# Edge attention stage: fp16 attribute parts made once, a scatter that sums four steps in PSUM, batched products

**Trace summary.** How to read it: one execution, slowest core, us unless ns; L and a number is a source line. 1 busy time by engine, 2 the same in 40 slices (tenths; PEclk the granted TensorE clock), 3 DMA queues, 4 the chain that set the end, 5 groups by cost and what they waited for, 6 DMA issues and landing times. The chain is left out here.

```text
span 2388.7 us, 45231 instructions
## 1 busy us (share of the span) xinstructions
PE 1884.4 (79%) x8943; PEld 1129.6 (47%) x8944; DVE 1393.7 (58%) x3768; ACT 936.4 (39%) x2303; POOL 550.8 (23%) x627
## 2 busy tenths in 40 slices
PE   4766666995996599798577999899898999765984
PEld 2444443553554355454344555555555555442553
DVE  8766775005203500177676888888888888753006
ACT  2155654000100100032016777778777777611000
POOL 1000000000000100000106555556555565410001
PEclk7556667997998799899798999999999999978997
DMA  2000001655104300322335666666666666585614
GB/s 87 4 1 0 0 0 55 197 157 182 54 21 126 115 22 29 102 88 66 98 118 155 183 177 175 176 173 179 180 176 180 172 182 176 155 283 154 204 51 141
DMA packets 227814, 286.32 MB, mean 120 GB/s; under 512 B 23848, under 2 KB 192112, under 8 KB 227763
## 3 DMA queue, kind: packets, MB, share of 16 engines
q1 hardware_dynamic: 186499, 147.61, 20.4%
q0 software_dynamic: 41280, 138.31, 19.6%
HBM read 224.80 MB, written 61.02 MB: 120 GB/s over the span
## 5 line engine op out<-in xcount | busy, mean ns | idle before, releaser
L1498 PE MATMUL edge_ps_d<-edge_w,edge_attr 65*128 65x512 f32 x880 | 444.8, 629 | 84.8 <-DMA edge_attr<-attr_t 83.4
L1477 POOL DMA_INDIRECT edge_kv<-kv,edge_src_now x440 | 459.7, 1045 | 201.1 <-issue 105.3
L814 PE MATMUL agg_sums<-first_adj,agg_parts 128*128 x2400 | 418.4, 337 | 54.7 <-DVE agg_parts L768 54.7
L814 PEld LDWEIGHTS agg_sums<-first_adj,agg_parts 128*128 128x128 f16 x2400 | 236.1, 99 | 237.8 <-issue 73.4
L1498 PEld LDWEIGHTS edge_ps_d<-edge_w,edge_attr 65*128 65x128 f32 x880 | 158.3, 198 | 233.0 <-issue 229.6
L1606 DVE SCALAR_TENSOR_TENSOR edge_prod<-edge_ps_q,all_q_scale,edge_kv 128x256 f32<-128x256 f32 x440 | 202.8, 478 | 99.8 <-DMA edge_kv<-kv,edge_src_now 96.9
L1549 ACT ACTIVATE edge_d_kv<-edge_ps_d 128x512 f32<-128x512 f32 x440 | 233.9, 600 | 38.5 <-PE edge_ps_d L1498 37.4
L1524 PE MATMUL edge_ps_m<-edge_message,edge_hot 128*128 128x256 f32 x880 | 218.9, 393 | 5.3 <-DVE edge_message L1619 5.3
L1524 PEld LDWEIGHTS edge_ps_m<-edge_message,edge_hot 128*128 128x128 f32 x880 | 175.0, 199 | 82.1 <-issue 61.7
L621 ACT ACTIVATE first_adj<-build_part 128x1200 f32 x136 | 159.3, 1171 | 120.5 <-PE build_part L654 98.4
L1629 DVE TENSOR_TENSOR edge_total<-edge_total,edge_ps_m 128x256 f32 x440 | 181.0, 411 | 26.3 <-PE edge_ps_m L1524 25.0
(11 more groups left out here) (268 smaller groups left out, 1983.9 us busy)
## 6 DMA issues: line engine op xcount, KB each, us to landing
adj_copy<-first_adj SPq DMA_DIRECT2D x8, 2500.0 KB, 9.9
second_adj<-adj_copy SPq DMA_DIRECT2D x6, 2500.0 KB, 10.0
edge_attr<-attr_t SPq DMA_DIRECT2D x440, 32.5 KB
edge_dst_all<-dst_place SPq DMA_DIRECT2D x110, 128.0 KB, 4.0
agg_t<-agg_staged SPq DMA_DIRECT2D x64, 200.0 KB, 1.9
agg_raw<-x SPq DMA_DIRECT2D x75, 128.0 KB, 2.1
gcn_agg<-agg_t SPq DMA_DIRECT2D x75, 128.0 KB, 2.1
edge_kv<-kv,edge_src_now POOLq DMA_INDIRECT x440, 4.6
```

Of the source, the lines that this page charges most:

```text
L814: last = nc.tensor.matmul(ps[:, par, h, 0:CHUNK], parts[:, s, part, h * P:(h + 1) * P], adj[:, s, bass.ds((j * 2 + par) * CHUNK, CHUNK)], ...
L1477: nc.gpsimd.indirect_dma_start(kv[:, k, :], None, io["kv"], bass.IndirectOffsetOnAxis(ap=src_now[:, k:k + 1], axis=0), bounds_check=NODES_ ...
L1498: nc.tensor.matmul(ps_d[:, k % G, :], attr[:, k, :], w[:, :], start=True, stop=True).then_inc(multiplied, 1)
```

**Starting point.**

| what | value |
|---|---|
| median of three runs | 2386.19 us (2380.69 to 2389.29) |
| the profiled execution, its span | 2390.31 us, 2388.7 us |
| attribute product, TensorE, fp32, 2 matmul records a step | 444.8 us busy, 629 ns a record |
| scatter, TensorE, fp32, 2 records a step | 218.9 us busy, 393 ns a record |
| gather issue, GpSimd, 440 | 459.7 us busy, 1045 ns each; 4.6 us from issue to landing |
| pair product, VectorE, 440 of 256 columns | 202.8 us, 478 ns each |
| score, VectorE, 440 | 175.2 us, 416 ns each |
| message, VectorE, 440 | 183.1 us, 474 ns each |
| add to the window's sum, VectorE, 440 | 181.0 us, 411 ns each |
| one-hot by two activations, ScalarE, 440 each | 140.5 and 179.6 us |
| silu of the attributes, ScalarE, 440 of 512 columns | 233.9 us, 600 ns each |

**Task.**

```python
dk = silu(edge_attr @ Wdk.T + bdk)          # edge_attr: 53125 x 64
dv = silu(edge_attr @ Wdv.T + bdv)
attn = sum(q[dst] * k[src] * dk, axis=1)
attn = silu(attn) * cosine_cutoff(edge_weight)
msg = v[src] * dv * attn[:, None]
agg = segment_sum(msg, dst)                 # 3125 x 256
out = x + agg @ Wo.T + bo
```

**Modification.** The attributes are rounded once into an fp16 high and low part, scaled by a power of two. Their largest absolute value is found during the second GCN sum (a pass over the attributes through VectorE, loaded by GpSimd's queue). The split is made in the GRU layer, in four of its five rounds: attributes loaded, rounded on ScalarE, the rest taken on VectorE, and both parts stored to DRAM. In the edge stage the high and low parts lie on 128 partitions, and three fp16 matmuls (weights high, weights low, bias) replace the fp32 one. The scatter of a group's four steps is summed in PSUM at a window offset held in registers; one VectorE add takes the first window and one ScalarE copy the four behind it. Pair products run on two steps at once and messages on four. The attention weight goes into the scatter's one-hot, which VectorE marks and ScalarE scales, so the messages no longer wait for the weight. Attribute loads have a ring of five groups, and a loop body holds ten groups.

The diff, cut to its core; of the edge stage (from the line of `ps_d` on) only the new lines stand here, since those they replace can be read in the kernel above:

```diff
+            def _(pool):
+                def load(piece, slot):
+                    for half in range(2):
+                        pool.dma_start(keep["attr_slots"][half * ATTR:(half + 1) * ATTR, slot, :], io["attr_t"][
+                            :, bass.ds(piece * PEAK_COLS + half * (EDGES_P // 2), PEAK_COLS)]).then_inc(attr_in[slot], 16)
+                for slot in range(2):
+                    load(slot, slot)
+                with pool.Fori(1, PEAK_PIECES // 2) as r:
+                    for slot in range(2):
+                        pool.wait_ge(attr_seen, r * 2 + slot - 1)
+                        pool.sem_inc(tick, 1)
+                        load(r * 2 + slot, slot)
...
+                    if attr_peak:
+                        for piece in range(PEAK_PIECES // CHUNKS):
+                            dve.wait_ge(attr_in[piece % 2], j * (32 * PEAK_PIECES // CHUNKS) + (
+                                par * (PEAK_PIECES // CHUNKS // 2) + piece // 2 + 1) * 32)
+                            nc.vector.tensor_reduce(
+                                keep["attr_peaks"][:, bass.ds(j * (2 * PEAK_PIECES // CHUNKS) + par * (
+                                    PEAK_PIECES // CHUNKS) + piece, 1)], keep["attr_slots"][:, piece % 2, :], AX.X,
+                                ALU.max, apply_absolute_value=True).then_inc(attr_seen, 1)
                     dve.wait_ge(free, j * 2 + par + 1)
...
+        def round_attr(act, i, piece):
+            act.wait_ge(attr_stored[piece], i * 64 + 1)
+            act.sem_inc(tick, 1)
+            act.wait_ge(attr_in[piece], i * 32 + 32)
+            act.sem_inc(tick, 1)
+            nc.scalar.activation(attr_high[:, piece, :], attr_raw[:, piece, :], ACT.Identity,
+                                 scale=keep["attr_scale"][:, 0:1]).then_inc(attr_rounded, 1)
+        def rest_of_attr(dve, i, piece):
+            dve.wait_ge(attr_rounded, i * PIECES + piece + 1)
+            nc.vector.scalar_tensor_tensor(attr_low[:, piece, :], attr_raw[:, piece, :], keep["attr_scale"][:, 0:1],
+                                           attr_high[:, piece, :], ALU.mult, ALU.subtract).then_inc(attr_split, 1)
...
+            def load_attr(i):
+                for piece in range(PIECES):
+                    for half in range(2):
+                        sp.dma_start(attr_raw[half * ATTR:(half + 1) * ATTR, piece, :],
+                                     io["attr_t"][:, attr_columns(i * PIECES + piece, half)]).then_inc(attr_in[piece], 16)
+            def store_attr(i):
+                for piece in range(PIECES):
+                    sp.wait_ge(attr_split, i * PIECES + piece + 1)
+                    sp.sem_inc(tick, 1)
+                    for part, of in enumerate((attr_high, attr_low)):
+                        for half in range(2):
+                            sp.dma_start(io["attr_parts"][part * ATTR:(part + 1) * ATTR, attr_columns(
+                                i * PIECES + piece, half)], of[half * ATTR:(half + 1) * ATTR, piece, :]).then_inc(
+                                attr_stored[piece], 16)
...
                 tanhs(i)
+                round_attr(act, i, 0)
                 for k in range(2, SLOTS):
                     copy_turned(i + 1, k)
+                    round_attr(act, i, k - 1)
             sigmoids(ROUNDS - 1)
...
                 update(i, lambda: take(i + 1, range(0, 2)))
+                for piece in range(PIECES):
+                    rest_of_attr(dve, i, piece)
             update(ROUNDS - 1)
...
+            ps_d = sc.ps("ps_d", [P, G - 1, 512])
             ps_q = sc.ps("ps_q", [P, G // 2, 2, D])
+            ps_m = sc.ps("ps_m", [P, G + 2, D])
...
+            def window_of(value):
+                return nc.s_assert_within(value & 31, 0, NODE_TILES - 1,
+                                          skip_runtime_bounds_check_because="the chip counted these windows itself")
+            def steps_on(value, k):
+                return nc.s_assert_within((value >> (5 + 3 * k)) & 7, 0, G,
+                                          skip_runtime_bounds_check_because="the chip counted these windows itself")
...
+                def load_attr(slot, at):
+                    for k in range(G):
+                        sp.dma_start(attr[:, slot * G + k, :], io["attr_parts"][:, bass.ds(at[k], P)]).then_inc(
+                            attr_in[slot], 16)
...
+                def step(g, m, at):
+                    if at is not None:
+                        sp.wait_ge(multiplied, g * G + (m + 1) * G)
                         sp.sem_inc(tick, 1)
+                        load_attr(m % RING, at)
+                def step_dst(g, m):
+                    sp.wait_ge(picks, g + m + 1)
+                    sp.sem_inc(tick, 1)
+                    load_dst(g + m + 2, m)
...
+                nc.gpsimd.memset(zero[:, :], 0.0).then_inc(set_up, 1)
+                nc.gpsimd.memset(total[:, 0, :], 0.0).then_inc(set_up, 1)
...
+                def make(i, m, value):
+                    g = i * BODY
+                    base = window_of(value)
+                    pe.wait_ge(paired, g * 2 + 2 * m + 2)
                     pe.sem_inc(tick, 1)
+                    pe.wait_ge(picks, g + m + 1)
+                    pe.sem_inc(tick, 1)
+                    for k in range(G):
+                        at = nc.s_assert_within(
+                            base + steps_on(value, k), 0, NODE_TILES - 1,
+                            skip_runtime_bounds_check_because="the chip counted these windows itself")
+                        for part in range(2):
+                            last = nc.tensor.matmul(
+                                ps_q[:, k // 2, k % 2, :], pick[:, m % 2 * G + k, :],
+                                q_parts[:, bass.ds(at, 1), part, :].rearrange("p a f -> p (a f)"),
+                                start=(part == 0), stop=(part == 1))
+                        if k % 2:
+                            last.then_inc(q_picked, 1)
+                    turn, slot = divmod(m, RING)
+                    pe.wait_ge(attr_in[slot], i * (BODY // RING * 16 * G) + (turn + 1) * (16 * G))
+                    pe.sem_inc(tick, 1)
+                    for k in range(G):
+                        pe.wait_ge(activated, g * G + m * G + (G if k == 0 else G + 1 if k == G - 1 else k + 1))
+                        pe.sem_inc(tick, 1)
+                        nc.tensor.matmul(ps_d[:, k % (G - 1), :], attr[:, slot * G + k, :], w_high[:, :], start=True, stop=False)
+                        nc.tensor.matmul(ps_d[:, k % (G - 1), :], attr[:, slot * G + k, :], w_low[:, :], start=False, stop=False)
+                        nc.tensor.matmul(ps_d[:, k % (G - 1), :], bias_row[:, :], bias_parts[:, :], start=False,
                                          stop=True).then_inc(multiplied, 1)
...
+                def scatter(g, m, value):
+                    pe.wait_ge(copied, g + m + 1)
                     pe.sem_inc(tick, 1)
+                    pe.wait_ge(messaged, g + m + 3)
                     pe.sem_inc(tick, 1)
+                    nc.tensor.matmul(ps_m[:, 0, :], zero[:, 0:P], zero[:, 0:D], start=True, stop=True)
+                    for b in (2, 4):
+                        nc.tensor.matmul(ps_m[:, b, 0:8], zero[:, 0:P], zero[:, 0:8], start=True, stop=True)
+                    for k in range(G):
+                        at = steps_on(value, k)
+                        pe.wait_ge(hots, g * G + m * G + k + 2 * G + 1)
                         pe.sem_inc(tick, 1)
...
+                        last = nc.tensor.matmul(ps_m[:, bass.ds(at, 1), :].rearrange("p a f -> p (a f)"),
+                                                hot[:, m % 2 * G + k, :], message[:, m % 2 * G + k, :], start=False,
+                                                stop=True, skip_group_check=True)
+                    last.then_inc(scattered, 1)
...
+                with pe.Fori(0, LOOPS - 1) as i:
+                    values = group_values(mybir.EngineType.PE, i * BODY, BODY + 1)
+                    for m in range(BODY):
+                        make(i, m + 1, values[m + 1])
+                        scatter(i * BODY, m, values[m])
+                values = group_values(mybir.EngineType.PE, LAST, BODY)
+                for m in range(BODY):
+                    if m + 1 < BODY:
+                        make(LOOPS - 1, m + 1, values[m + 1])
+                    scatter(LAST, m, values[m])
...
+                def activate(g, m, tiles):
+                    for k in tiles:
+                        act.wait_ge(messaged, g + m + 1)
                         act.sem_inc(tick, 1)
+                        act.wait_ge(multiplied, g * G + m * G + k + 1)
+                        act.sem_inc(tick, 1)
+                        nc.scalar.activation(d_kv[:, m % 2 * G + k, :], ps_d[:, k % (G - 1), :], ACT.Silu,
+                                             scale=d_scale[:, 0:1]).then_inc(activated, 1)
+                def gate(g, m):
```

(116 more changed lines are left out.)

403 lines of the change are left out of this document (206 added, 197 removed).

**Outcome.** New time over old: 1.0673, so slower.

The changed kernel takes 2545.34 us (median, 2539.84 to 2553.32) against 2385.98 us beside it: ratio 1.0673, 95% interval 1.0638 to 1.0707. It is slower by 6.7%, some 159 us.

What follows compares the result with a forecast made beforehand. The prediction took the edge stage's chain through the gather as the bound. Groups 40 us and clearing 5 us less, attribute traffic 20 us and peak pass with weights' split 10 us more: 15 us less, 2371 us, 8 in 10 between 2310 and 2430.

Steps and rivals of the forecast that it cites:

- The attribute split in the GRU layer: GRU layer: loading 13.6 MB of attributes and storing as much in four rounds costs 5 us a round, 20 us.
- A steady group: Edge stage: one group falls from 7.0 us to 6.6 us, so 40 us less.
- the chain through the gather: Edge stage: index copy, four gathers, pairing and messages close the cycle, some 14 us for two groups.
- emptier engines: Edge stage: with deeper attribute loads, they take away some stalls on top of 4.2 us in place of 4.75.
- The attribute product: Edge stage: the change takes about a quarter of its columns off, but only part lies on the gather chain.
- The peak pass and the weights' split: Preparation outside the edge stage's steady groups: together they add some 10 us.
- the 5 us at the start of the stage: Edge stage's start: a smaller clearing saves 5 us.
- The named way to the other side: Edge stage: gather chain stays at 7.0 us through VectorE's order, preparation costs remain, about 2420 us; slower overall 0.38.

**Why the prediction was wrong.**

The prediction was 2371 us in 2310 to 2430, a gain of 15 us made of 45 us won in the edge stage and 30 us paid for preparation. Measured are 2545 us. The cause is twofold. The GRU layer grew by 81 us, mostly because the next round's rows are issued behind the attribute traffic; with these rows issued by ScalarE alone the layer took 55 us less and the kernel 71. And the edge stage has nine long groups of 13 to 17 us, 74 us in all above the others, at the turns of a loop whose body grew from two groups to ten; with the body of the kernel before made as long and nothing else, that kernel took 38 us more. Against these the steady groups won only some 10 us.

- **The attribute split in the GRU layer: 20 us forecast, 81 measured.** The step was "nearly all that share would allow: I take 5 us a round". It added bytes to a round as if they flowed beside the compute. The program order forbids this: SyncE issues the stores once VectorE has split, then the next loads, then the next round's rows, and TensorE waited 88.6 us in four rounds for those. With the rows issued by ScalarE the layer took 206.5 us in place of 262. What is left over the 181 us of before, 25 us, is near the 20 us of the estimate, though it was not taken apart: the place in the queue was what the step did not look at. Its own figures left no room either: 80 GB/s at a DMA share of 0.27 make 296 GB/s at a full share, and 320 were asked for.
- **The loop of ten groups: not in the sum at all, 74 us measured.** The diff shows the body growing from two groups to ten, and the prediction gave it no price. At the first turn TensorE, VectorE and ScalarE stand still for 3.0, 5.1 and 5.5 us, and 103 packets of instructions were moved in the stage where the kernel before moved 4. With only the body of the kernel before made as long, its stage moved 99 packets and the kernel took 38 us more, so the length of the body is a cause by itself. This agrees with the Trainium skill, "Runtime: NRT & Kernel Launch", section "Instruction fetch mechanics": a taken branch whose target isn't in the window of loaded code stalls until it is fetched. How much of the 8 us a turn is code loading isn't settled. Two other parts are seen and were not taken apart: in five of the nine long groups the granted clock fell to 0.57 to 0.69 (16.3 us on average, 13.7 in the two that kept 1.00), and the changed kernel loads 10 or 11 register values on each of the three engines at the top of a turn. With a body of two groups the code stayed loaded (4 packets), and each of 54 turns still cost 1.9 us, so that kernel was slower still, by 55 us.
- **A steady group: 6.6 us forecast, 7.27 measured, from 7.4.** That the chain through the gather closes the cycle fits what was measured: with the bias matmul left out, TensorE had up to 1.7 us less to do a group and the group stayed at 7.26 us. No run shortened the chain itself. Two things were mis-sized. The stage before is 829 us, not the 774 us of a stretch that ended before it did, so a group took 7.4 us, not 7.0; the chain as written down, about 5, 4.7 and 4.75 us for two groups, adds up to 14.45 and not to 14. And behind the last gather the forecast put 4.2 us in place of 4.75; it became 4.6, since marking, the weight, the add and one message over four steps stand in a row behind the scores. On top it took off more for "emptier engines", with no row behind it. Those were off the chain: VectorE has 147 us less work in the stage, and waits for the gather instead (192 us in place of 97). At the full granted clock a group took 7.25 us before and 7.30 after, so the change won nothing there.
- **The attribute product: "about a quarter of the columns" less, no time less.** Three fp16 matmuls take 0.855 us a step where the fp32 product took about 0.86. The trace shows 0.42 us idle ahead of the weight load of the two-row bias operand, and 0.2 us a step of it and of the load behind it exposed; with the operand on 128 rows a step takes 0.65 us. The Trainium skill, "TensorE: Matmul & The Clock Gate", section "The mechanism", says in its list of what overlaps that a weight load overlaps running matmuls only when its row group differs. Here loads and matmuls on the same 128 rows overlapped, 0.22 us apart, and the load on two rows did not; the measurement decides. In all it mattered little, 23 us, since TensorE wasn't the pace.
- **The peak pass and the weights' split: 10 us forecast, 14 measured** (3.5 up to the GRU layer, 10 before the edge stage). That was about right, and the 5 us at the start of the stage were seen: the first gather is issued 1.4 us into it, not 6.6.
- **The named way to the other side** (the chain stays at 7.0 us a group, 30 us of preparation "and more", 2420 us) had the edge stage's steady part right. It lacked both large terms.

**What to carry to other kernels.**

Added traffic is to be priced by where it stands in the issuing engine's program as well as by its bytes: look for a load that the next stretch needs and that is now issued behind a store waiting for compute. A loop's body has a price at each turn, which can be read from the distance of one instruction's repeats and from the instruction queue's packets; a longer body saves turns and can make each of them load code, so both ends are to be measured. Before taking work off busy engines, follow the chain that closes the cycle: here a fifth less work on VectorE (147 of 698 us) and a seventh less on ScalarE (93 of 636 us) moved a group by 0.1 us at most.

**What was not expected of the hardware.**

The same edge code, behind an edit in another stage, moved 56 packets of instructions in place of 103, and its stage took 869 us in place of 893.5. So what a loop's turn costs is not settled by the loop alone; that it depends on where the code lies is a guess that no run tested.

With the loop body of two groups every sixteenth group took about 13.4 us. There it is the granted clock: it was 0.62 in these groups, and 1.00 in the groups ahead of them. A long group at full clock and one of the 13.4 us:

```profile
1458.57:1467.83 9.26, 8.54 (x36) 3.44 (x37) 5.73 (x16) 4.91 (x10) 4.45 (x5) 1.00 0.58 169
1475.25:1488.61 13.36, 13.04 (x41) 5.37 (x41) 5.78 (x16) 5.52 (x11) 4.53 (x6) 0.62 0.44 128
```

From 1482 to 1486 us the granted clock was 0.50, the lower level of 1.2 GHz, and a 128x512 matmul's record lasted 0.6 us in place of 0.38. TensorE had stood still for 1.1 us before the fall, as it does at every turn of that loop; why the clock falls at only every eighth of them is open.
